# Linear attention on eight cores: GpSimd powers of -1 in place of VectorE reciprocals

**Trace summary.** The page is one execution under the profiler, slowest core; times in us unless marked ns, Lnnn a source line. Parts: engine busy times, 40 slices in busy tenths (PEclk is TensorE's granted clock), DMA queues, the critical chain, the costliest instruction groups (busy, mean ns, idle before and its releaser), DMA issues.

```text
span 525.5 us, 8679 instructions; the slowest of 8 cores (517.2 to 525.5 us)
## 1 busy us (share of the span) xinstructions
PE 420.2 (80%) x2850; PEld 331.9 (63%) x2850; DVE 347.2 (66%) x857; ACT 227.7 (43%) x581; POOL 182.3 (35%) x282
## 2 busy tenths in 40 slices
PE   3396978875488999999999999966647799999900
PEld 3265757653487689767986698736425577777700
DVE  2969697872466845888488838889896255433334
ACT  6322231421387851774268425868212233333203
POOL 4300201010154520446035513466764535443202
PEclk9789897979599999999999999998568899999955
DMA  7731222134830001100110001894121212111052
GB/s 191 186 92 28 49 75 52 51 80 128 272 95 2 0 2 44 40 22 32 32 41 1 22 22 41 254 316 137 51 80 52 72 46 64 54 56 45 7 158 81
DMA packets 36470, 40.38 MB, mean 77 GB/s; under 512 B 4963, under 2 KB 31844, under 8 KB 36425
## 3 DMA queue, kind: packets, MB, share of 16 engines
q1 hardware_dynamic: 33452, 32.46, 21.6%
q0 software_dynamic: 2976, 7.38, 4.4%
HBM read 25.60 MB, written 11.47 MB: 71 GB/s over the span
## 4 chain that ended last, share of the span: by engine, by line
PE 47%; DVE 20%; ACT 5%; DMA 3%; issue 3%; POOL 1%; another core or an unknown queue 1%; SPq 1%; DVEq 0%; ACTq 0%; POOLq 0%
PE c_ring L68 5%; PE c_ring L69 5%; PE c_ring L70 5%; PE c_score L1214 4%; PE c_ring L1249 3%; PE c_ring L1237 3%; PE e_yps L68 3%; PE e_hps L68 3%; PE e_hps L70 2%; PE e_yps L69 2%; PE e_yps L70 2%; DVE c_top L1495 2%; PE e_hps L69 2%; DVE e_w_lo L1959 2%; PE e_tps L2133 2%
## 5 line engine op out<-in xcount | busy, mean ns | idle before, releaser
L1131 POOL TENSOR_SCALAR c_E<-c_E,c_recip 128x256 f32<-128x256 f32 x128 | 59.0, 479 | 65.9 <-DVE c_recip L1501 65.9
L1409 ACT ACTIVATE c_E<-c_score,c_bias 128x256 f32<-128x256 f32 x128 | 59.0, 483 | 0.0
L2249 DVE TENSOR_TENSOR e_hT_lo<-e_tps,e_hT_hi 128x512 fp32r<-128x512 f32 x23 | 15.9, 691 | 41.1 <-ACT e_hT_hi L2206 34.1
L2058 POOL DMA_INDIRECT expert_shares<-e_y_sb,e_xb x23 | 25.0, 1087 | 51.5 <-DVE e_y_sb L2257 51.0
L1237 PE MATMUL c_ring<-s_ident,c_E 128*128 128x128 f32 x256 | 35.9, 280 | 7.4 <-POOL c_E L1131 6.0
L1495 DVE TENSOR_REDUCE c_top<-c_score 128x4 f32<-128x1024 f32 x32 | 39.0, 1219 | 3.2 <-PE c_score L1214 2.9
L1237 PEld LDWEIGHTS c_ring<-s_ident,c_E 128*128 128x128 f32 x256 | 27.9, 142 | 16.7 <-POOL c_E L1131 11.6
L1249 PE MATMUL c_ring<-c_PT,c_V 128*64 128x256 f32 x256 | 33.8, 390 | 0.7 <-DVE c_PT L1478 0.4
L363 POOL TENSOR_TENSOR g_rms<-g_msq,s_neg_half 128x2 f32<-128x2 f32 x4 | 2.8, 695 | 91.0 <-DVE g_msq L772 91.0
L2200 ACT ACTIVATE e_h_f<-e_hps 128x512 f32<-128x512 f32 x23 | 13.7, 597 | 40.5 <-PE e_hps L70 33.8
L464 PE MATMUL g_grp<-g_level_x,g_level_k 128*128 128x256 f32 x128 | 29.4, 379 | 0.0
(11 more groups left out here) (302 smaller groups left out, 1358.7 us busy)
## 6 DMA issues: line engine op xcount, KB each, us to landing
e_w_raw<-in_L_ffn_w_dram SPq DMA_DIRECT2D x16, 512.0 KB, 10.2
dispatched_rows<-s_unfilled SPq DMA_DIRECT2D x1, 3036.0 KB, 15.6
c_wkv_raw<-in_L_xattn_w_kv_dram SPq DMA_DIRECT2D x4, 512.0 KB, 10.2
e_share<-expert_shares SPq DMA_DIRECT2D x8, 256.0 KB, 6.2
g_level_x<-g_level_q SPq DMA_DIRECT2D x16, 96.0 KB, 2.3
g_x_in<-in_x_dram SPq DMA_DIRECT2D x4, 256.0 KB, 4.0
g_base_x<-g_base_f SPq DMA_DIRECT2D x16, 64.0 KB, 2.0
g_level_x<-g_level_q SPq DMA_DIRECT2D x16, 64.0 KB, 2.1
```

Of the source, the lines that this page charges most:

```text
L1131: ins = nc.gpsimd.tensor_scalar(e, e, recip[:, p % 4, j, tt:tt + 1], 1.0, ALU.mult, ALU.mult)
L1409: ins = nc.scalar.activation(E[:, p % 4, j, tt, :], score[:, 2 * (p % 2) + j, tt, :], ACT.Exp, bias=bias[:, p % 4, j, tt:tt + 1], scale=SCALE,
L2058: nc.gpsimd.indirect_dma_start(shares, bass.IndirectOffsetOnAxis(xb[:, b % XB, D:D + 1].bitcast(I32), 0), y_sb[:, b % YB, :], None, bounds ...
```

**Timings so far.**

- time, median of 3 runs: 525.6 us (524.18 to 525.86)
- profiled execution, its own time: 527.18 us
- its span, slowest core: 525.5 us (cores 517.2 to 525.5)
- PE busy: 420.2 us (80%)
- DVE busy: 347.2 us (66%)
- ACT busy: 227.7 us (43%)
- POOL busy: 182.3 us (35%)
- chain that ended last, by engine: PE 47%, DVE 20%, ACT 5%

**Computes.**

```python
q = q * sigmoid(q);  k = 1.0 - sigmoid(f);  g = log_sigmoid(f)      # (B, T, H, Dk); here B=4 a core, T=256, H=8
def step(S, inp):
    qt, kt, vt, gt = inp
    S = exp(gt)[..., None] * S + kt[..., None] * vt[..., None, :]
    return S, einsum('bhk,bhkv->bhv', qt, S)
o = o * rsqrt(mean(o * o) + 1e-5) * g_weight
x = layernorm(x + o @ Wo)
```

**Modification.** VectorE's two reciprocals of each sequence go; GpSimd raises the same halves to the power -1 with `tensor_tensor` and a broadcast column of -1, after it has made `k` (which reads the tile `a` that `R` shares). A semaphore `inverted` tells VectorE, which waits for it in `base_factors` before the second and the third product. `first_factors` stays at place 6 of the merges.

```diff
-    CHAIN = ["clamp", "D1", "C1", "D2", "C2", "R0", "R1", "base0", "base1", "base2", "base3", "D4", "C4"]
+    CHAIN = ["clamp", "D1", "C1", "D2", "C2", "base0", "base1", "base2", "base3", "D4", "C4"]
...
-        FACTORS_AT = [6, 8, 12]
+        FACTORS_AT = 6
...
+            nc.gpsimd.memset(neg_one[:], -1.0).then_inc(const_made, 1)
...
+            def inverses(n):
+
+                pool.wait_ge(k_made, n + 2)
+                for which, (f, step) in enumerate(((Dx, "D2"), (C, "C2"))):
+                    pool.wait_ge(chain, chained(n, step))
+                    src, to = half(f[:], 4, which), half(R[:], 4, which)
+                    nc.gpsimd.tensor_tensor(to, src, neg_one[:].unsqueeze(2).broadcast_to([P, N // 8, 4]), ALU.pow).then_inc(inverted, 1)
...
             keys(0)
+            pool.wait_ge(const_made, 3)
+            inverses(0)
             nc.gpsimd.memset(level_k[:], 0.0).then_inc(level_k_zero, 1)
             nc.gpsimd.memset(base_x[:], 0.0).then_inc(base_x_zero, 1)
             for i in range(B - 1):
                 reset(i + 1)
                 keys(i + 1)
+                inverses(i + 1)
                 power(i, msq_made, rms, msq, rms_made)
                 scales(i)
...
-            def inverse(n, which):
-
-                if which == 0:
-                    ve.wait_ge(k_made, n + 2)
-                    after(n, "D2")
-                    do(n, "R0", dve.reciprocal(half(R[:], 4, 0), half(Dx[:], 4, 0)))
-                else:
-                    after(n, "C2")
-                    do(n, "R1", dve.reciprocal(half(R[:], 4, 1), half(C[:], 4, 1)))
...
-                    if u == 2:
-                        after(n, "R1")
+                    if u == 0:
+                        ve.wait_ge(k_made, n + 2)
                     elif u == 1:
                         ve.wait_ge(q_made, n + 2)
-                        after(n, "R0")
+                        ve.wait_ge(inverted, 2 * n + 2)
+                    elif u == 2:
+                        ve.wait_ge(inverted, 2 * n + 3)
...
             first_factors(0)
-            inverse(0, 0)
-            inverse(0, 1)
             split_weight("wo")
             base_factors(0)
```

More of the change, by code:

```diff
@@ L142, in linear_attention_pass @@
     NU = len(USES)
-    CONSTS = 2 + 1 + MASKED
+    CONSTS = 3 + 1 + MASKED
     assert NU % 4 == 0
@@ L161, in linear_attention_pass @@
         zero = sb("zero", [P, 1])
+        neg_one = sb("neg_one", [P, 1])
         base_mask = sb("base_mask", [P, P])
@@ L205, in linear_attention_pass @@
         v_made = sem("v_made"); k_made = sem("k_made")
-        d_reset = sem("d_reset"); chain = sem("chain"); tail_chain = sem("tail_chain")
+        inverted = sem("inverted"); d_reset = sem("d_reset"); chain = sem("chain"); tail_chain = sem("tail_chain")
         spread = [sem("spread_base"), sem("spread_low"), sem("spread_high")]
@@ L214, in linear_attention_pass @@
         counted = [x_loaded, res_loaded, x_stored, x1_made, xT_ps, xT_hi, xT_lo, f_ps, q_ps, v_ps, a_made, gate_made,
-                   q_made, v_made, k_made, d_reset, chain, tail_chain, cross_read, high_read,
+                   q_made, v_made, k_made, inverted, d_reset, chain, tail_chain, cross_read, high_read,
                    scales_made,
@@ L730, in between @@
                 def between(k_):
[L732 to L737, removed]
+                    if factors_of is not None and k_ == FACTORS_AT:
+                        first_factors(factors_of)
                 ve.wait_ge(o_ps, n + 1)
```

**Effect.** Slower: a run takes 57.9% more time than it did.

| | before | after |
|---|---|---|
| time, median of 4 runs | 525.13 us (524.18 to 525.86) | 829.02 us (827.68 to 830.17) |
| ratio | | 1.579 (95% interval 1.575 to 1.583) |
| span of the profiled execution, slowest core | 525.5 us | 826.0 us |
| DVE busy | 347.2 us | 338.4 us |
| POOL busy | 182.3 us | 510.7 us |

The kernel became 304 us slower. TensorE is busy for as long as before, in a longer span; GpSimd's busy time grew by 328 us. The page of after shows where: in the 40 slices of the span (20.7 us each here), POOL (GpSimd) is full in four blocks of about four slices, and PE (TensorE) and DVE (VectorE) all but stand still in them.

The account below looks back on a forecast made before the run. The prediction took VectorE to bound the first pass: three sequences losing 22.5 us each and the first 26.5 us, together 94 us, added to 525.6 us gave 620 us, with a range of 512 to 900 us.

Parts of the forecast that it names:

- VectorE sets the pace of the first pass: First pass: TensorE waits 9.4 us for VectorE's product after the inverses, so VectorE's loss or gain moves the end.
- The window: GpSimd, first pass: both powers of a sequence must fit into about 6 us, perhaps 2 us for the first sequence.
- the same sum: First pass: pair of powers less window and 3.5 us of reciprocals; three sequences lose 22.5 us each, the first 26.5.
- lets a quarter of it grow: GpSimd's power, likeliest case: a quarter of the 500 ns grows with columns, 62 ns a column, 16 us a power.
- a ceiling: GpSimd's power: all 500 ns grows with columns, 250 ns a column, 64 us a power, ending near 1000 us.
- strongest rival: GpSimd's power: 500 ns nearly all fixed, both powers hide, about 514 us; chance of faster by over 0.3% was 0.24.

**Why the prediction was wrong in its size.**

The main cause: GpSimd's power costs 0.16 us for each column of 128 values. At 256 columns it takes 41.2 us, and VectorE, which sets the pace of the first pass, waits for two of them in each of four sequences. The waits come to 306.7 us, the time grew by 304 us, and with a product in place of the power, everything else left, the kernel took 517.4 us, 1.6% below the 526.5 us of the kernel before in the same set of runs.

- That VectorE sets the pace of the first pass, so that what it loses moves the end, held. VectorE's product that reads the second inverse, the third of four base products in each sequence, started for the last sequence at 101.75 us before and at 402.81 us after, 301 us later; from there to the end of the span it took 423.8 us before and 423.2 us after. All of the loss lies in the first pass.
- The window was about right. The prediction set about 6 us, between the moment the first input is there and the moment the second result is asked for, for the two powers of a sequence (2 us for the first sequence), and the trace of before has 5.3 to 5.9 us (2.0 us), beside 3.5 us of removed reciprocals. Put 82.4 us, the measured pair, into the same sum: three sequences lose 82.4 - 6 - 3.5 = 72.9 us, the first 82.4 - 2 - 3.5 = 76.9 us, 295.6 us together, and 525.6 + 295.6 = 821 us, 8 us short of the measured 829. Between the two profiled executions the span grew by 300.5 us, 5 us more than this sum.
- A term that the prediction did not have makes up about half of these 5 us. GpSimd clears the tile into which the first sequence's base factors are spread by DMA, and the change puts this clearing behind the first two powers. The DMA then started 2.8 us after the last base product had ended, where before it started 0.02 us after. TensorE's first scores came that much later, and VectorE's merges of the base blocks waited 1.1 and 0.8 us for them, where before they had no wait. The third base products of the first and second sequences lie 75.8 us further apart than before, where the sum has 72.9. That is read from the traces; no run moved the clearing alone.
- The step that failed is the price of the power: "lets a quarter of it grow: 62 ns a column, 16 us a power". GpSimd's power on 128x2 takes 695 ns in the kernel before, 500 ns more than its product of the same shape (195 ns). Of these 500 ns not a quarter but about two thirds grow with the columns: 0.16 us for each of two columns is 0.32 us. So a power took 41.2 us and not 16, and the loss was 304 us and not 94. Nothing measured stood behind the quarter. The same two instructions gave a ceiling, 250 ns a column and a time near 1000 us, and 829 us lies nearer to that than to 620.
- The prediction's strongest rival, that the 500 ns is nearly all a fixed part and the powers hide in the window, is refuted for the power: with it on 64 columns an instruction took 10.6 us and the kernel 583.0 us. The hiding itself is real: the product at 0.73 us hides whole. Even then only 9.1 of the 13.9 us of reciprocals came off, and not about 12 as that rival had it. By the traces the first sequence's delayed DMA, which started 2.1 us late there, is part of the difference.
- What could have been the reason and was not: runs of 4 with a repeated exponent (all operands dense: 41.3 us a power, 829.0 us in all), and the values (a base of ones: 41.2 us, 827.9 us in all).

The Trainium skill, GPSIMD Engine Reference, section "3.1 Elementwise — side-by-side cycle accounting", gives GpSimd's `tensor_tensor` add about 2.6 cycles for each element, and keeps elementwise work on VectorE as the rule. At the 1.2 GHz of an example there this is an estimate of 2.2 ns a column; the product in place of the power agrees: 725 ns on average at 256 columns and 195 ns at 2 make (725 - 195) / 254 = 2.1 ns a column. The power cost some 75 times that, 160 ns.

**What to carry to other kernels.**

An operation that was only seen on a few columns has no known price at a wider shape: its instruction time holds a fixed part and a part for each column, and two points are needed to tell them apart. Until there are, sum the change by the worst of the two readings as well, and see whether the window still holds. When work is moved to an idle engine, what counts is not how idle that engine is but whether the moved instruction, at that engine's price, fits between the moment its input is there and the moment its result is asked for; here that was 3 us for a power of 41. Look also at what stands behind the moved instruction in that engine's order: here a clearing that a DMA waits for came 2.8 us too late.

**What the runs showed of the hardware that was not expected.**

- GpSimd's `tensor_tensor` power: 0.70 us at 128x2 (exponent -0.5; the others -1), 10.6 us at 128x64, 41.2 us at 128x256, a straight line of 0.37 us and 0.16 us a column. At 128x256 it is the same with dense or broadcast operands, and with a base of ones.
- VectorE's reciprocal of the same 128x256, at 1.73 us four times its product (0.42 us), is still 24 times faster than that power.
- GpSimd's product of that shape took 0.73 us, so this engine was slow at the power, not in general.
